# Attention scores computed as four quarters of the array, and the narrow layer's weighing moved beside the wide one's, in a four-layer cross-attention kernel

## The chip, the cores and the metric

The kernel runs on one core of a Trainium2 chip. The metric is the device time of one execution in microseconds (us); lower is better.

## The reference

The input x is 16 batches of 128 tokens with 128 channels, the context is 16 batches of 128 tokens with 256 channels, all in fp32. Four cross-attention layers follow one another, in the order wide, wide, narrow, wide.

```
wide layer (16 heads of 64), three times:
  q = x @ Wq ; k = ctx @ Wk ; v = ctx @ Wv
  logits = q k^T / 8 + col_bias          # col_bias: -20 * (1 - mask) on the columns of four tokens
  out = softmax(logits) @ v
  x = out @ Wo + bo + x
narrow layer (16 q heads of 8, 4 k/v heads, each shared by 4 q heads), once:
  xn = x / sqrt(mean(x^2) + eps) * w
  q = xn @ wq ; k = ctx @ wk ; v = ctx @ wv
  x = x + softmax(q k^T / sqrt(8)) @ v @ wo
```

## The kernel before, in words

**Tiling.** A wide layer is cut into 4 groups of 4 batches (512 tokens), so there are 12 wide groups ("ws" 0 to 11), each with 8 pairs of heads: 96 pairs. The narrow layer is cut into 8 groups ("ng") of 2 batches, each with 4 repeats of q heads. Work goes by slots. A slot is one 128x512 block of scores: a wide pair has two (one for each head, 192 in all), a narrow repeat has two (one for each batch, 64 in all). `slot_table` writes the order: 256 slots, and from slot 100 to slot 225 two wide slots and two narrow ones take turns. In this document "the mixed stage" is that stretch, four slots in it (one pair and one repeat) are a period, and four periods (one narrow group) a cycle.

**Products.** [...] Projections (k, q, v of the wide layers, and nk, nq, nv, ny of the narrow one) are split in a high and a low fp32r part and take three products each (`three`, L531 to L533): 512 columns each for a wide piece, and k and v have two steps of contraction, so 6 instructions, q and y have 3. They go to a ring of three banks `ps_p`, in the order in which `numbered` counts the pieces: a piece waits until the piece three before it has been copied out (`wait_bank`, the semaphores `used`). y accumulates in `ps_y`. The scores of a pair are plain fp32 products of 64 rows by 128 columns, 8 of them, one for each batch and head (L639); the heads h=0 and h=1 use rows 0 to 63 and 64 to 127 and different banks. The weighing of a wide pair (L680) is 8 fp32 products of 128 rows by 64 columns, that of a narrow repeat (L687) 8 of 128 rows by 32 columns. Each fp32 product shows in the trace as two loads and two matmuls. Both kinds of weighing write the same single bank `ps_o` (`ORING` is 1), so each waits until the one before has been copied out (`o_lo`).

**A slot's way.** After the scores, VectorE (DVE) adds the bias and takes the row minimum (`minima`, wide) or the maximum (`maxima`, narrow); ScalarE (ACT) computes the exponentials with their sums (`exps`, L854); DVE takes the reciprocal; GpSimd (POOL) multiplies (`norm`, L480); DVE transposes 32x32 blocks (`turn`, L1031); SyncE (SP) writes the block to HBM and reads it back crossed into `probsT`, a ring of `PTR` = 6 slots. `OLAG` = 7 slots after a unit's second score block PE weighs it, 9 slots after in the mixed stage (`weigh_at`). For wide units ACT and DVE copy the result as high and low parts (`o_upper`, `o_lower`), and `y_piece` follows two slots later; for narrow ones DVE adds it to `no_sum`.

**Order.** Each engine walks the slots in order; the tables `UNITS` (weighings) and `PIECES` (projections and the rest) say in which slot PE issues what. In a slot PE issues first the scores, then weighings, then pieces. All engines are in order, so a wait holds what stands behind it. Wide scores of slot n wait until the exponentials of slot n-2 are done, because there are three score banks.

**The narrow k.** Each narrow k head has its own 32 partitions. `nk` is a zeroed block of 4 x 256 columns, of which partition group h holds the head's values in column block h only. ACT takes a high part for some rows (`nk_upper`), and DVE fills the four pieces with four instructions of 32 x 256 (`nk_lower`, L964).

**The start.** The bias of the wide layers is one product of small rows that DVE makes; PE issues it right after the first scores, ahead of that slot's k and v pieces (L702), and waits there for the rows.

## Time and profile before

| what | value |
|---|---|
| three runs, median (lowest to highest) | 747.03 us (746.17 to 749.65) |
| profiled execution, time | 746.86 us |
| profiled execution, span | 745.0 us |
| granted clock of TensorE, mean | 0.993 |
| busy share PE / weight loads / DVE / ACT / POOL | 96% / 76% / 74% / 82% / 48% |
| from HBM, to HBM | 79.22 MB, 67.11 MB |

The span is the time from the first to the last instruction of the profiled execution; the execution's own time is 1.9 us more. A matmul's busy time overlaps that of the next, so the distance from one start to the next tells more than the duration. Wide pairs alone stand at 6.43 us each from about 68 us to 305 us of the span; the mixed stage reaches from about 340 us to 630 us; three blocks of pairs alone follow, to the end.

### The profile page before, as it was taken

The page shows a single profiled execution, that of the slowest core. Times are in us where ns is not written, and L with a number is a line of the kernel's source. Part 1 is how long each engine was busy: PE and PEld are TensorE (multiplying, and loading weights), DVE is VectorE, ACT ScalarE, POOL GpSimd, SP SyncE. Part 2 cuts the span into 40 slices and gives each one's busy share as a digit, 9 for nine tenths or more (in the row PEclk, how much of TensorE's full clock was granted, in tenths as well). Part 3 has the DMA queues.
Part 4 walks back from the last instruction along what each step waited for, and adds up shares of the span by engine and source line. Part 5 has one row for each costly group of instructions (what it writes and reads, how often), then busy time and mean ns, then how long its engine had stood idle before and what let it go on. Part 6 is the DMA issues. An engine that isn't in the chain of part 4 may idle for free.

```text
span 745.0 us, 19122 instructions
## 1 busy us (share of the span) xinstructions
PE 712.2 (96%) x5733; PEld 564.4 (76%) x5733; DVE 554.1 (74%) x2563; ACT 614.6 (82%) x2547; POOL 359.8 (48%) x436
## 2 busy tenths in 40 slices
PE   7989999999999999999999999999999999899996
PEld 6767877777777787877777786778787777677774
DVE  6466676676766766667898988898989898667673
ACT  4897887877988877778899999999999999677782
POOL 5563543433555433344456676847565555333331
PEclk8999999999999999999999999999999999999999
DMA  6394665555667555554677798868777777655543
GB/s 221 96 271 156 191 192 171 177 174 166 207 216 227 169 168 172 162 164 148 209 231 235 219 281 235 258 215 249 227 234 230 234 233 227 193 164 176 161 152 113
DMA packets 182774, 147.60 MB, mean 198 GB/s; under 512 B 13616, under 2 KB 145808, under 8 KB 182672
## 3 DMA queue, kind: packets, MB, share of 16 engines
q1 hardware_dynamic: 182016, 146.33, 63.6%
q8 instruction: 46, 0.75, 0.5%
q14 instruction: 56, 0.46, 0.2%
q10 hardware_dynamic: 656, 0.06, 0.1%
HBM read 79.22 MB, written 67.11 MB: 196 GB/s over the span
## 4 chain that ended last, share of the span: by engine, by line
PE 67%; DVE 15%; issue 8%; ACT 3%; POOL 3%; DMA 2%; SPq 1%; ACTq 0%; POOLq 0%
PE ps_p L531 12%; PE ps_p L533 11%; PE ps_p L532 11%; PE ps_o L680 10%; PE ps_s L639 10%; PE ps_y L531 4%; DVE probs L1031 4%; DVE ps_s L1014 3%; PE ps_y L533 2%; PE ps_y L532 2%; ACT probs L854 2%; DVE o_hl L1042 2%; PE ps_s L650 2%; DVE nmax L1014 2%; PE ps_o L687 2%
## 5 line engine op out<-in xcount | busy, mean ns | idle before, releaser
L854 ACT ACTIVATE probs<-ps_s,nmax 128x128 f32<-128x128 f32 x1024 | 366.8, 387 | 97.9 <-DVE nmax L1014 92.9
L480 POOL TENSOR_TENSOR probs<-probs,rden 128x512 f32<-128x512 f32 x252 | 262.7, 1043 | 351.9 <-DVE rden L1025 350.4
L1014 DVE CUSTOM_DVE_ANT_0 ps_s<-ps_s,bias 128x128 f32<-128x128 f32 x768 | 200.0, 324 | 114.1 <-issue 114.1
L854 ACT ACTIVATION_READ_ACCUMULATOR probs<-ps_s,nmax 128x1 f32 x1024 | 230.7, 225 | 0.0
L1031 DVE STREAM_TRANSPOSE probs<-probs 128x512 f32<-128x512 f32 x252 | 174.9, 694 | 3.4 <-POOL probs L480 3.2
L639 PEld LDWEIGHTS ps_s<-k_sb,q_sb 64*128 64x128 f32 x1536 | 93.2, 187 | 33.9 <-ACT probs L854 23.5
L680 PE MATMUL ps_o<-probsT,v_sb 128*64 128x128 f32 x1504 | 102.8, 279 | 12.9 <-DMA probsT<-blocks 7.3
L639 PE MATMUL ps_s<-k_sb,q_sb 64*128 64x128 f32 x1536 | 111.6, 285 | 1.7 <-ACT probs L854 1.2
L1014 DVE DVE_READ_ACCUMULATOR2_ANT nmax<- 128x1 f32 x768 | 110.5, 144 | 0.0
L680 PEld LDWEIGHTS ps_o<-probsT,v_sb 128*64 128x64 f32 x1504 | 80.5, 136 | 30.3 <-issue 14.8
L1042 DVE TENSOR_TENSOR o_hl<-ps_o,o_hl 128x512 fp32r<-128x512 f32 x94 | 64.7, 688 | 23.9 <-ACT o_hl L828 23.4
L531 PE MATMUL ps_p<-c_hl,w_hl 128*128 128x512 f32 x192 | 78.9, 411 | 2.9 <-DVE nk L964 2.8
L531 PE MATMUL ps_p<-w_hl,c_hl 128*128 128x512 f32 x192 | 76.2, 397 | 0.0
L532 PE MATMUL ps_p<-c_hl,w_hl 128*128 128x512 f32 x192 | 75.5, 393 | 0.0
L532 PE MATMUL ps_p<-w_hl,c_hl 128*128 128x512 f32 x192 | 75.4, 393 | 0.0
L533 PE MATMUL ps_p<-c_hl,w_hl 128*128 128x512 f32 x192 | 75.3, 392 | 0.0
L533 PE MATMUL ps_p<-w_hl,c_hl 128*128 128x512 f32 x192 | 75.3, 392 | 0.0
L785 ACT ACTIVATE k_sb<-ps_p 128x512 f32<-128x512 f32 x96 | 62.0, 645 | 3.7 <-PE ps_p L533 3.7
L790 ACT ACTIVATE q_sb<-ps_p 128x512 f32<-128x512 f32 x96 | 60.5, 630 | 3.4 <-PE ps_p L533 3.4
L797 ACT ACTIVATE v_sb<-ps_p 128x512 f32<-128x512 f32 x96 | 61.5, 640 | 0.0
L1020 DVE TENSOR_REDUCE nmax<-ps_s 128x4 f32<-128x512 f32 x64 | 43.6, 681 | 23.7 <-PE ps_s L650 23.4
L828 ACT ACTIVATE o_hl<-ps_o 128x512 fp32r<-128x512 f32 x94 | 57.9, 616 | 3.6 <-PE ps_o L680 2.4
(126 smaller groups left out, 1106.1 us busy)
## 6 DMA issues: line engine op xcount, KB each, us to landing
blocks<-probs SPq DMA_DIRECT2D x252, 256.0 KB, 2.5
probsT<-blocks SPq DMA_DIRECT2D x504, 128.0 KB, 2.8
raw<-in_raws SPq DMA_DIRECT2D x28, 256.0 KB, 3.9
raw<-in_raws SPq DMA_DIRECT2D x24, 192.0 KB, 3.1
xT<-in_x SPq DMA_DIRECT2D x4, 256.0 KB, 4.6
out_x<-xT SPq DMA_DIRECT2D x4, 256.0 KB, 3.5
v_sb<-in_rows ACTq DMA_DIRECT2D x1, 49.5 KB, 3.1
tok_i<-in_tokens ACTq DMA_DIRECT2D x1, 1.5 KB, 2.6
```

Source lines behind the costliest of these rows:

```text
L480: pool.tensor_tensor(p, p, rden[:, n % 4, :].unsqueeze(1).unsqueeze(3).to_broadcast([P, NB32, 4, BL]), ALU.mult).then_inc(norm_done, 1)
L531: pe.matmul(out_ap, a_h, b_l, start=first, stop=False, skip_group_check=True)
L532: pe.matmul(out_ap, a_l, b_h, start=False, stop=False, skip_group_check=True)
L533: return pe.matmul(out_ap, a_h, b_h, start=False, stop=last, skip_group_check=True)
L639: mm = pe.matmul(ps_s[(n + h) % SRING][:, tok(b)], q_sb[part, p % 2, tok(b)], k_sb[part, p % 2, tok(b)], start=True, stop=True)
L680: mm = pe.matmul(ps[h * HD:(h + 1) * HD, tok(b)].rearrange("p (i q) -> p i q", i=NB32), v_sb[:, p // 4, b, at:at + HD], probsT[:, (first + ...
L785: sign_used(act.activation(k_sb[:, p % 2, :], bank_of("k", ws, p)[:, :], ACT.Copy), "k", ws, p)
L797: sign_used(act.activation(v_sb[:, i // GB, i % GB, :], bank_of("v", ws, i)[:, :], ACT.Copy), "v", ws, i)
L854: last = act.activation(dst, src, ACT.Exp, scale=scale, bias=nmax[:, n % 4, j:j + 1], accum_out=den[:, n % 4, j:j + 1])
L1014: last = dve.tensor_tensor_reduce(sc, sc, bias[:, layer, :], 1.0, FAR, ALU.add, ALU.min, nmax[:, n % 4, j:j + 1])
L1031: dve.transpose(p, p).then_inc(turned, 1)
L1042: dve.tensor_tensor(o_hl[:, p % 2, 1, :], o_bank(kind, s, p)[:, :], o_hl[:, p % 2, 0, :].bitcast(F32), ALU.subtract).then_inc(o_lo, 1)
```

## The change

- The scores of a wide pair are cut in quarters: for each batch and head two products of 64 rows by 64 columns (the first and the second 64 queries), which write partitions 0 to 63 and 64 to 127 of the head's bank. 16 products in place of 8, in the order batch, head, half.
- The narrow weighing is now a piece, "no", in the ring of the projections' banks `ps_p`, and comes first among the pieces of its slot. `ps_o` serves wide units alone.
- In the mixed stage a wide unit is weighed 11 slots after its scores in place of 9, so that both weighings fall in the slot of the next wide scores: scores, wide weighing, narrow weighing. Before, the narrow one stood there and the wide one two slots later, behind narrow scores. y moves by two slots with it.
- `probsT` has 8 slots in place of 6.
- `nk_lower` is one DVE instruction of 128 x 256 to a new tile `nk_lo`; POOL then spreads it with one multiplication of 128 x 4 x 256 by a mask of flags (`nk_spread`), one slot later than DVE. POOL no longer clears `nk` at the start. The narrow scores wait for POOL (`nk_ready`).
- PE issues the bias product at the end of slot 0, behind that slot's v and k pieces.

```diff
-PR, PTR, DR = 8, 6, 8
+PR, PTR, DR = 8, 8, 8
...
-    return n + OLAG + (2 if AT["n", 0, 0, 0] <= n < AT["n", NG - 1, 2, 0] else 0)
+    if kind == "n":
+        return n + OLAG + (2 if n < AT["n", NG - 1, 2, 0] else 0)
+
+    return n + OLAG + (4 if AT["n", 0, 0, 0] <= n < AT["n", NG - 1, 0, 0] else 2 if AT["n", NG - 1, 0, 0] <= n <
+                       AT["n", NG - 1, 2, 0] else 0)
...
     for ng in range(NG):
+        for r in range(REP):
+            found.setdefault(weigh_at("n", ng, r), []).insert(0, ("no", ng, r))
...
-NTH = numbered(("k", "q", "v", "mean", "spread", "nk", "nq", "nv", "ny", "t"))
+NTH = numbered(("k", "q", "v", "mean", "spread", "nk", "nq", "nv", "no", "ny", "t"))
...
                 if u >= PTR // 2:
-                    sp.wait_ge(o_ready, O_NTH[SLOTS[2 * u - PTR][:3]] + 1)
+                    kind, s, p, _ = SLOTS[2 * u - PTR]
+                    if kind == "w":
+                        sp.wait_ge(o_ready, O_NTH[kind, s, p] + 1)
+                    else:
+                        wait_made(sp, "no", s, p)
...
-            pool.memset(nk[:, :, :, :].bitcast(F32), 0.0).then_inc(cleared, 1)
...
+            def nk_spread(ng):
+
+                wait_used(pool, "nk", ng)
+                if ng > 1:
+                    pool.wait_ge(scores_ready, AT["n", ng - 2, REP - 1, 1] + 1)
+                elif ng == 0:
+                    pool.wait_ge(columns_loaded, 16 * 3)
+                shape = [P, KV, NT]
+                pool.tensor_tensor(nk[:, ng % 2, :, :], nk_lo[:, :].bitcast(F32).unsqueeze(1).to_broadcast(shape),
+                                   flags_sb[:, 2:2 + KV].unsqueeze(2).to_broadcast(shape), ALU.mult)\
+                    .then_inc(nk_ready, 1)
...
+                for piece in PIECES.get(n - 2, ()):
+                    if piece[0] == "nk":
+                        nk_spread(piece[1])
...
+            def score(n, h, b, c, keys=T):
+
+                p = SLOTS[n][2]
+                part, at = slice(h * HD, (h + 1) * HD), b * T + c * HD
+                return pe.matmul(ps_s[(n + h) % SRING][c * HD:(c + 1) * HD, b * T:b * T + keys],
+                                 q_sb[part, p % 2, at:at + HD], k_sb[part, p % 2, b * T:b * T + keys], start=True,
+                                 stop=True)
+
             def wide_scores(n):
...
+                wait_scorable(n)
                 for b in range(GB):
                     for h in range(2):
-                        part = slice(h * HD, (h + 1) * HD)
-                        mm = pe.matmul(ps_s[(n + h) % SRING][:, tok(b)], q_sb[part, p % 2, tok(b)],
-                                       k_sb[part, p % 2, tok(b)], start=True, stop=True)
+                        for c in range(2):
+                            mm = score(n, h, b, c)
                         if b == GB - 1:
                             mm.then_inc(scores_ready, 1)
...
                 if b == 0:
-                    wait_used(pe, "nk", ng)
+                    pe.wait_ge(nk_ready, ng + 1)
                     wait_used(pe, "nq", ng, r // 2)
...
+            def no_piece(ng, r):
+                first = AT["n", ng, r, 0]
+                wait_bank(pe, "no", ng, r)
+                wait_crossed(pe, first // 2)
+                wait_used(pe, "nv", ng)
+                ps = bank_of("no", ng, r)
+                for b in range(NB):
+                    for h in range(KV):
+                        mm = pe.matmul(ps[32 * h:32 * h + 32, tok(b)].rearrange("p (i q) -> p i q", i=NB32),
+                                       nv[:, b, h, VPAD - RD * r:VPAD - RD * r + 32],
+                                       probsT[:, (first + b) % PTR, :, h, :], start=True, stop=True)
+                mm.then_inc(made, 1)
...
                 if n == 0:
                     wide_scores(0)
-                    pe.wait_ge(ident_ready, 3)
-                    pe.wait_ge(rows_ready, WIDE)
-                    pe.matmul(ps_y[:, 0:WIDE * T], alpha[:, :], sel[:, :, :].rearrange("p l t -> p (l t)"), start=True,
-                              stop=True).then_inc(bias_made, 1)
...
+                if n == 0:
+                    pe.wait_ge(ident_ready, 3)
+                    pe.wait_ge(rows_ready, WIDE)
+                    pe.matmul(ps_y[:, 0:WIDE * T], alpha[:, :], sel[:, :, :].rearrange("p l t -> p (l t)"), start=True,
+                              stop=True).then_inc(bias_made, 1)
...
             def nk_lower(ng):
                 dve.wait_ge(nh_hi, NH_NTH["nk", ng] + 1)
-                if ng > 1:
-                    dve.wait_ge(scores_ready, AT["n", ng - 2, REP - 1, 1] + 1)
-                for h in range(KV):
-                    part = slice(32 * h, 32 * h + 32)
-                    last = dve.tensor_tensor(nk[part, ng % 2, h, :], bank_of("nk", ng)[part, 0:NT],
-                                             nh[part, 0:NT].bitcast(F32), ALU.subtract)
-                sign_used(last, "nk", ng)
+                wait(dve, nk_ready, ng)
+                sign_used(dve.tensor_tensor(nk_lo[:, :], bank_of("nk", ng)[:, 0:NT], nh[:, 0:NT].bitcast(F32),
+                                            ALU.subtract), "nk", ng)
...
+            def n_sum(ng, r):
+                wait_made(dve, "no", ng, r)
+                o = bank_of("no", ng, r)[:, 0:NT]
+                if r == 0:
+                    wait(dve, no_lo, ng)
+                    sign_used(dve.tensor_copy(no_sum[:, :], o), "no", ng, r)
+                else:
+                    wait_used(dve, "no", ng, r - 1)
+                    sign_used(dve.tensor_tensor(no_sum[:, :], o, no_sum[:, :], ALU.add), "no", ng, r)
```

## Rows read from the trace of the kernel before

**Rows 1.** The page: granted clock in 40 slices, in tenths.

```profile
PEclk8999999999999999999999999999999999999999
```

**Rows 2.** Stretches: us; busy PE, loads, DVE, ACT, POOL (instructions); clock, DMA share, GB/s.

```profile
100.00:200.00 100.00, 100.00 (x789) 79.91 (x790) 66.55 (x367) 79.66 (x322) 39.23 (x38) 1.00 0.57 178
370.00:610.00 240.00, 231.11 (x2014) 181.78 (x2013) 217.09 (x855) 225.86 (x990) 148.52 (x209) 1.00 0.78 236
```

**Rows 3.** PE's timeline, a pair alone: start, us, engine, line, tile, shape, count.

```profile
99.87 1.16 PE L639 MATMUL ps_s<-k_sb,q_sb 64*128 64x128 f32 x16
100.96 1.09 PE L680 MATMUL ps_o<-probsT,v_sb 128*64 128x128 f32 x16
101.98 0.50 PE L531 MATMUL ps_y<-o_hl,wo_hl 128*128 128x512 f32 x1
102.32 0.39 PE L532 MATMUL ps_y<-o_hl,wo_hl 128*128 128x512 f32 x1
102.55 0.39 PE L533 MATMUL ps_y<-o_hl,wo_hl 128*128 128x512 f32 x1
...
106.29 0.38 PE L639 MATMUL ps_s<-k_sb,q_sb 64*128 64x128 f32 x2
```

**Rows 4.** PE's timeline, one cycle of the mixed stage; in brackets idle time.

```profile
515.61 1.16 PE L639 MATMUL ps_s<-k_sb,q_sb 64*128 64x128 f32 x16
516.70 0.65 PE L687 MATMUL ps_o<-probsT,nv 128*32 128x128 f32 x16
517.28 0.50 PE L531 MATMUL ps_y<-o_hl,wo_hl 128*128 128x512 f32 x1
...
520.86 0.39 PE L650 MATMUL ps_s<-nk,nq 128*128 128x512 f32 x1
521.18 1.09 PE L680 MATMUL ps_o<-probsT,v_sb 128*64 128x128 f32 x16
522.59 0.50 PE L531 MATMUL ps_p<-c_hl,w_hl 128*128 128x512 f32 x1 [0.31 <-DVE nk L964]
...
537.84 0.39 PE L650 MATMUL ps_s<-nk,nq 128*128 128x512 f32 x1
538.82 1.09 PE L680 MATMUL ps_o<-probsT,v_sb 128*64 128x128 f32 x16 [0.59 <-issue]
...
552.25 0.38 PE L639 MATMUL ps_s<-k_sb,q_sb 64*128 64x128 f32 x2
```

**Rows 5.** Waits, whole span: who waited for whom, us in total, times, longest.

```profile
PEld ps_s L639 <- ACT probs L854: 23.5, 62, 1.0
...
ACT nh L812 <- DVE nk L964: 4.3, 7, 0.6
...
PE ps_p L531 <- DVE nk L964: 3.8, 8, 1.0
```

**Rows 6.** Groups by line and shape: busy us, mean ns of one, idle before.

```profile
L964 DVE TENSOR_TENSOR nk<-ps_p,nh 32x256 fp32r<-32x256 f32 x32 | 13.1, 410 | 0.3
L1052 DVE TENSOR_TENSOR no_sum<-ps_o,no_sum 128x256 f32<-128x256 f32 x24 | 9.8, 409 | 1.1 <-PE ps_o L687 0.8 <-issue 0.3
L480 POOL TENSOR_TENSOR probs<-probs,rden 128x512 f32<-128x512 f32 x252 | 262.7, 1043 | 351.9 <-DVE rden L1025 350.4
L470 POOL TENSOR_TENSOR w_hl<-raw,w_hl 128x512 fp32r<-128x512 f32 x12 | 15.5, 1291 | 0.3
```

**Rows 7.** Timeline of PE at the start.

```profile
15.62 0.66 PE L702 MATMUL ps_y<-nq 96*128 96x384 f32 x1 [3.39 <-DVE nq L940]
16.08 0.63 PE L531 MATMUL ps_p<-w_hl,c_hl 128*128 128x512 f32 x1
...
21.20 0.49 PE L531 MATMUL ps_p<-w_hl,c_hl 128*128 128x512 f32 x1
...
24.81 1.16 PE L639 MATMUL ps_s<-k_sb,q_sb 64*128 64x128 f32 x16
```

**Rows 8.** Timeline of ACT at the start.

```profile
19.54 0.61 ACT L797 ACTIVATE v_sb<-ps_p 128x512 f32<-128x512 f32 x1
```

More of the change, by code:

```diff
@@ L142, in unit_table @@
     for kind, s, p, h in SLOTS:
-        if h == 1:
+        if kind == "w" and h == 1:
             found.setdefault(weigh_at(kind, s, p), []).append((kind, s, p))
@@ L261, in build_program @@
         nh = sb("nh", [P, 512], F32R)
+        nk_lo = sb("nk_lo", [P, NT], F32R)
         nv = sb("nv", [P, NB, KV, 2 * VPAD + RD])
@@ L668, in weigh @@
                     pe.wait_ge(exp_done, NS - SRING + 1)
-                if kind == "w" and s == WS - 1 and p > PAIRS - 3:
+                if s == WS - 1 and p > PAIRS - 3:
                     wait(pe, o_lo, O_NTH[kind, s, p - 2] + 1)
@@ L673, in weigh @@
                 ps = o_bank(kind, s, p)
-                if kind == "w":
-                    for b in range(GB):
-                        if p % 4 == 0:
-                            wait_used(pe, "v", s, GB * (p // 4) + b)
-                        for h in range(2):
-                            at = (2 * (p % 4) + h) * HD
-                            mm = pe.matmul(ps[h * HD:(h + 1) * HD, tok(b)].rearrange("p (i q) -> p i q", i=NB32),
-                                           v_sb[:, p // 4, b, at:at + HD], probsT[:, (first + h) % PTR, :, b, :],
-                                           start=True, stop=True)
-                else:
-                    wait_used(pe, "nv", s)
-                    for b in range(NB):
-                        for h in range(KV):
-                            mm = pe.matmul(ps[32 * h:32 * h + 32, tok(b)].rearrange("p (i q) -> p i q", i=NB32),
-                                           nv[:, b, h, VPAD - RD * p:VPAD - RD * p + 32],
-                                           probsT[:, (first + b) % PTR, :, h, :],
-                                           start=True, stop=True)
@@ L691, in weigh @@
-                mm.then_inc(o_ready, 1)
+                for b in range(GB):
+                    if p % 4 == 0:
+                        wait_used(pe, "v", s, GB * (p // 4) + b)
+                    for h in range(2):
+                        at = (2 * (p % 4) + h) * HD
+                        mm = pe.matmul(ps[h * HD:(h + 1) * HD, tok(b)].rearrange("p (i q) -> p i q", i=NB32),
+                                       v_sb[:, p // 4, b, at:at + HD], probsT[:, (first + h) % PTR, :, b, :],
+                                       start=True, stop=True)
@@ L734, in _ @@
                         nv_piece(*of)
+                    elif what == "no":
+                        no_piece(*of)
                     elif what == "mean":
@@ L817, in nv_copy @@
                 if ng:
-                    act.wait_ge(o_ready, O_NTH["n", ng - 1, REP - 1] + 1)
+                    wait_made(act, "no", ng - 1, REP - 1)
                 else:
-                    act.wait_ge(cleared, 2)
+                    act.wait_ge(cleared, 1)
                 sign_used(act.activation(nv[:, :, :, VPAD:VPAD + RD], bank_of("nv", ng)[:, 0:NB * KV * RD]
@@ L858, in _ @@
             for n in range(FIRST - 5, LAST):
-                for kind, s, p in UNITS.get(n - 1, ()):
-                    if kind == "w":
-                        o_upper(s, p)
+                for _, s, p in UNITS.get(n - 1, ()):
+                    o_upper(s, p)
                 if n in NSUM:
@@ L959, in nk_lower @@
                 dve.wait_ge(nh_hi, NH_NTH["nk", ng] + 1)
-                if ng > 1:
-                    dve.wait_ge(scores_ready, AT["n", ng - 2, REP - 1, 1] + 1)
-                for h in range(KV):
-                    part = slice(32 * h, 32 * h + 32)
-                    last = dve.tensor_tensor(nk[part, ng % 2, h, :], bank_of("nk", ng)[part, 0:NT],
-                                             nh[part, 0:NT].bitcast(F32), ALU.subtract)
-                sign_used(last, "nk", ng)
+                wait(dve, nk_ready, ng)
+                sign_used(dve.tensor_tensor(nk_lo[:, :], bank_of("nk", ng)[:, 0:NT], nh[:, 0:NT].bitcast(F32),
+                                            ALU.subtract), "nk", ng)
             def nq_lower(ng, i):
@@ L1079, in _ @@
                         n_update(*of)
+                    elif what == "no":
+                        n_sum(*of)
                 for unit in UNITS.get(n - 1, ()):
@@ L1137 @@
         flags[p, 1] = p % 32 // RD % 2
+        flags[p, 2 + p // 32] = 1.0
     wk, wq, wv, wo = (stacked(name) for name in ("Wk", "Wq", "Wv", "Wo"))
```

31 lines of the change are left out of this document (10 added, 21 removed).

## The prediction

> **What bounds the kernel now.** I read the page's granted clock first, then busy time by stretches, then PE's timeline of one pair and of one cycle, and last the waits. The clock is at its upper level nearly everywhere [rows 1], so the distance from start to start on PE tells what a group costs. Where pairs stand alone, PE's records leave no gap in 100 us, while DVE is busy for 67 us and ACT for 80 [rows 2]: PE alone sets the end there, and whatever shortens a pair's row of matmuls shortens the kernel. In the mixed stage PE is busy for 231 of 240 us, but ACT for 226, DVE for 217 and POOL for 149 [rows 2]. Records of ACT and DVE overlap their neighbours, so these shares are upper bounds. Still, PE and ACT are close together: a gain on PE there is not passed on whole. The profiled execution took 746.86 us with a span of 745.0, 1.9 us around it; the median of the runs is 747.03, so the sum can be read against either.
>
> **Quarters.** The scores of a pair take 100.96 - 99.87 = 1.09 us, the wide weighing 101.98 - 100.96 = 1.02 us [rows 3]. Both have 16 records of 128 columns, two at a time: the scores side by side on two halves of the rows, the weighing on two halves of the columns. The narrow weighing has 16 such records, four at a time, and takes 517.28 - 516.70 = 0.58 us [rows 4]. From 1.02 to 0.58 the steps fall from 8 to 4, so a step is 0.44 / 4 = 0.11 us, and 0.58 - 0.44 = 0.14 us are entry and way out. Quarters have 32 records. If four run at a time they are 8 steps with 64 columns of weights each, as in the wide weighing: 8 x 0.11 + 0.14 = 1.02 us. That is 0.07 less than now for each of 96 pairs, 6.7 us. What makes the present form dearer is that its weights have 128 columns. No row shows rows and columns halved at once. Bounds: at the low end of the cost the way out into the weighing falls away too, as both forms are then 64 columns wide (priced under switches, 8.6 us more); at the high end only two of four overlap, 16 steps and 1.90 us (a rival below). I take 1.02, since four at a time already run on the columns and two at a time on the rows, which are the two directions that are combined.
>
> **Switches of form.** A block of full 128x128 products that follows small ones loses time in its first step: 102.32 - 101.98 = 0.34 us against 102.55 - 102.32 = 0.23, so 0.11 [rows 3]. The first narrow scores ahead of a weighing take 521.18 - 520.86 = 0.32 against 0.23, so 0.09 on the way in [rows 4]. Before, a period has scores, narrow weighing, full products, narrow scores, wide weighing, full products. The change puts the wide weighing between the scores and the narrow weighing, where one switch small to small is added (0.09) while the wide weighing's own way in (0.09), its after-effect (0.11), and its way out into full ones (0.09) go: 0.20 us for each of 32 periods, 6.4 us.
> The Trainium skill says in "TensorEngine Tiling (Array Packing)", section Key Properties, that a change of the tiling mode, not of the tile alone, drains TensorE. Rows and columns both count in that mode, so by it quarters followed by the wide weighing still drain, and 0.09 is paid at each such place; the trace agrees as far as it shows 0.09 to 0.11 at each change of form [rows 3, 4]. If width alone decided, the sum would come out 8.6 us lower.
>
> **Waits of the wide weighing.** The one bank of the weighings makes it wait for DVE's addition of the narrow unit: 538.82 - 537.84 = 0.98 us, 0.66 more than the 0.32 without a wait, once in a cycle [rows 4]. With the banks parted and four slots between wide weighings it goes: 8 x 0.66 = 5.3 us. What is late next is the bank of the ring: the narrow weighing takes one of three. Mostly three pieces lie between it and the next user of its bank, but in the slot with nk the first nq piece is that user, and it then waits until DVE has done two minima and the addition. The addition itself takes 0.41 us [rows 6]. I put 0 to 0.5 us for each of 8 cycles, and take 0.2: 1.6 us back. Behind that nq stand the next narrow scores, and DVE's maximum waits for those.
>
> **The narrow k.** Now DVE spends 4 x 0.41 = 1.64 us, afterwards one instruction of 128 x 256 from PSUM, 0.41 us by its neighbour in shape; PE waited 3.8 us in all at 8 places for it, and ACT 4.3 at 7 [rows 5, 6]. DVE is 1.2 us faster for each of 8 groups, which is more than the longest of these waits (1.0). So the 3.8 us on PE go. POOL gets one instruction with 1024 columns: twice the cost of 512, between 2 x 1.04 and 2 x 1.29 = 2.1 to 2.6 us [rows 6], together 17 to 21 us. It stands ahead of the normalisation of its slot. POOL is busy for 149 of 240 us [rows 2], and rises to about 69%; behind it the next normalisation, DVE's block transpose one slot later and the write by SP wait. A slot is 36.64 / 16 = 2.3 us long (552.25 - 515.61) [rows 4], a normalisation takes 1.04, so 1.3 us of the 2.1 to 2.6 fit in the same slot and the transpose has a slot more to spare. The narrow scores that need the result come four slots after it. I price it at 0 (0 to 1 us a group). The cleared `nk` that goes lies on POOL at the start ahead of work that waits for loads: 0.
>
> **The ring of 8.** It lets SP's crossing start where it waited for a unit three pairs back; with 11 slots of lag six slots would not do. 0 by itself, and 0 to -2 us.
>
> **The start.** PE waits 3.39 us for the rows of the bias; then v and k of slot 0 take 21.20 - 16.08 = 5.12 us, 0.43 each, at the lower clock (1.2 GHz), where others take 0.23 [rows 3, 7]. Afterwards they stand in the wait, still at the upper clock, 12 x 0.23 = 2.8 us, and the bias goes out at 15.6 as before, since its rows set it. The next v follows at about 16.1 in place of 21.2. It doesn't help by 5 us: q of slot 1 needs the bank that ACT frees after the first exponentials, and those wait for the bias. ACT starts that copy at 19.54 [rows 8] and it ends at 20.1. From there q and k (9 matmuls, 2.1 us) reach the second scores at 22.3 in place of 24.81 [rows 7]. If the clock falls in the new gap of some 2.5 us, these nine take 3.9 and it is 24.0. So 0.8 to 2.5; later waits for the first crossings can take it back (0). I take 1.5.
>
> **Sum.** Quarters 6.7, switches 6.4, bank wait 5.3 - 1.6 = 3.7, nk 3.8, start 1.5. The three middle ones, 13.9 us, lie in the stage where ACT has work for up to 226 of 240 us. A cycle's four periods would go from 36.6 to 36.6 - 13.9/8 - 4 x 0.07 = 34.6 us, and ACT's share of a cycle is 36.6 x 226/240 = 34.5 at most. ACT also wins 4.3 us that it waited for nk. That fits only just, and I give back 2 us for periods that the exponentials end. Total: 6.7 + 13.9 + 1.5 - 2.0 = 20.1 us, 746.9 - 20.1 = 726.8. I say 727.
>
> **Rivals.**
> *The mixed stage is bound by ACT and the score banks.* Wide scores wait for the exponentials two slots back. If these end each period now, PE's 10 us of switches and bank waits turn into waits, and only what shortens DVE and ACT stays (nk, 3.8). For it: ACT's 226 of 240 [rows 2], and the weight loads of the scores waited 23.5 us at 62 places for the exponentials [rows 5]. Against it: loads run ahead of the matmuls, so most of that is hidden, and the rows of the cycle show PE held by DVE and by issue, not by ACT [rows 4]. 747 - 6.7 - 3.8 - 1 = 735.5, say 736.
> *No drain between equal widths.* 96 x 0.09 = 8.6 more: 718. For it only that both are 64 columns wide; against it that each change of form seen has its price.
> *Quarters overlap by two.* If of the four tiles two share a path (both halves of the queries read the same rows of k at the same time), the scores take 16 steps: 16 x 0.11 + 0.14 = 1.90 us, 0.81 more than now, 96 x 0.81 = 78 us. With the other gains of 13: 747 + 78 - 13 = 812. It decides from the point where the group of scores takes 1.09 + 13.4/96 = 1.23 us, 1.4 steps over what I expect. Against it: the narrow weighing feeds four different streams of 128 rows at once without loss.
> *The ring of three is too short.* Should the narrow weighing's bank cost 0.6 us in each of 32 periods, 19 us, all is taken up: 746. Against it: three pieces with 1 us and more of PE's work lie between in most slots.
>
> **How the numbers follow.** The forecast 0.67 (its own range 720 to 734), bound by ACT 0.16, no drain 0.06, overlap by two 0.07, the ring 0.04. Less than 0.5% (3.7 us) is what a measurement of this kernel can't tell from no change. Faster: 0.67 + 0.16 + 0.06 = 0.89; same 0.04; slower 0.07. The range that leaves out no more than two in ten: 718 to 737, with both unknown costs but the overlap in it.
>
> **What would show it.** In the profile after, a group of scores has 32 records and 1.02 us to the weighing (1.90 by the rival of two); pairs alone stand at 6.36 us in place of 6.43. In the mixed stage a cycle takes about 34.8 us; the weighings stand behind one another, no row has DVE's nk as releaser, and if ACT binds, the idle time ahead of wide scores is released by its exponentials. POOL shows 8 instructions of 2.1 to 2.6 us. At the start the second scores stand at 22 to 24. The forecast is wrong if the quarters' group is over 1.1 us, or if the cycle stays above 35.8.

## The result and the profile after

The changed kernel takes 727.75 us (median of four runs, 727.08 to 730.14) against 746.6 of the kernel before beside it: a ratio of 0.9746, 95% interval 0.9717 to 0.9775. The forecast was 727. The profiled execution has a span of 725.5 us against 745.0, so 19.5 us are to be found in the traces.

Part of that goes along with TensorE's granted clock; whether the change itself raises it, no run parts. In the runs timed beside the experiments, the kernel before takes 742.4 to 745.8 us in its 11 runs with a mean granted clock of 0.995 or 0.997, and 749.0 to 751.2 in its 13 runs at 0.986. The three runs of the kernel after at 0.995 to 0.998 take 727.1 to 728.2. At about the same clock the gain is thus some 16 us of the 19. The two profiled executions differ in the same way: before has 6.8 us at the lower level (1.2 GHz) ahead of its second scores, after has none there.

This is the page after: span, busy time and the groups in order of cost (busy us, mean ns of one, idle time before and its releaser).

```profile
span 725.5 us, 22183 instructions
...
PE 699.9 (96%) x7269; PEld 549.5 (76%) x7269; DVE 544.1 (75%) x2539; ACT 611.1 (84%) x2547; POOL 372.1 (51%) x443
...
L664 PE MATMUL ps_s<-k_sb,q_sb 64*64 64x128 f32 x3072 | 106.0, 275 | 2.1 <-ACT q_sb L830 1.0
```

The same stretch of pairs alone and a whole cycle, by windows (columns as in [rows 2]):

```profile
100.00:200.00 100.00, 100.00 (x1050) 78.73 (x1049) 67.60 (x362) 80.88 (x323) 41.03 (x39) 1.00 0.58 181
501.91:537.41 35.50, 34.91 (x377) 27.68 (x376) 32.22 (x130) 33.83 (x152) 22.90 (x33) 1.00 0.78 241
```

And a pair alone on PE's timeline:

```profile
127.70 1.10 PE L664 MATMUL ps_s<-k_sb,q_sb 64*64 64x128 f32 x32
128.74 1.09 PE L714 MATMUL ps_o<-probsT,v_sb 128*64 128x128 f32 x16
```

PE is still without a gap where pairs stand alone, and the quarters' 32 records take 128.74 - 127.70 = 1.04 us to the weighing (1.03 in most pairs) where the halves took 1.09 [rows 3]. The cycle takes 35.50 us in place of 36.64 [rows 4], and PE is busy for 98% of it. The switches of form can be read off PE's timeline of that cycle:

```profile
502.94 1.09 PE L714 MATMUL ps_o<-probsT,v_sb 128*64 128x128 f32 x16
503.97 0.65 PE L727 MATMUL ps_p<-probsT,nv 128*32 128x128 f32 x16
504.54 0.39 PE L555 MATMUL ps_p<-c_hl,nw_hl 128*128 128x256 f32 x1
...
507.43 0.39 PE L685 MATMUL ps_s<-nk,nq 128*128 128x512 f32 x1
507.66 0.40 PE L555 MATMUL ps_y<-o_hl,wo_hl 128*128 128x512 f32 x1
507.89 0.40 PE L556 MATMUL ps_y<-o_hl,wo_hl 128*128 128x512 f32 x1
```

The first narrow scores, which had a weighing behind them and took 0.32 us, take 0.23 (507.66 - 507.43), and the full product behind them takes 0.23 in place of the 0.34 it took behind a weighing. The wide weighing still takes 1.03 us to the narrow one, and the narrow one 0.57. That is the prediction's 0.09 + 0.11 = 0.20 us a period. To see where the rest is I lay the starts of the same scores side by side. Slots are numbered as in the kernel's table, and the numbers are distances on PE's timeline:

| from slot to slot | what lies there | before | after | gain |
|---|---|---|---|---|
| start to 2 | loads, rows of the bias | 24.81 | 22.26 | 2.6 |
| 2 to 12 | first crossings | 30.07 | 29.05 | 1.0 |
| 12 to 96 | pairs alone (42) | 270.76 | 268.21 | 2.6 |
| 96 to 110 | first narrow k, entry to the mixed stage | 40.60 | 38.18 | 2.4 |
| 110 to 222 | mixed stage, 7 cycles | 258.37 | 249.74 | 8.6 |
| 222 to 232 | its end | 30.06 | 28.26 | 1.8 |
| 232 to the end | pairs alone, last pairs | 90.33 | 89.77 | 0.6 |

In the cycle the forecast was 34.8. One place shows a wait about as long as what is missing. PE's timeline in the third period:

```profile
523.33 0.39 PE L557 MATMUL ps_p<-w_hl,c_hl 128*128 128x512 f32 x1
523.57 0.39 PE L685 MATMUL ps_s<-nk,nq 128*128 128x512 f32 x1
524.49 0.50 PE L555 MATMUL ps_y<-o_hl,wo_hl 128*128 128x512 f32 x1 [0.54 <-DVE o_hl L1076]
```

From the narrow scores to the `y` product it is 0.92 us where 0.23 is usual: 0.69 us are lost to the low part of the wide output, which DVE delivers late. That is the size of the wait for the output bank that went (0.66 us; before, `PE ps_o L680 <- issue: 4.2, 6, 1.3` in the same stretch of waits). The waits from 357 to 600 us have it as their largest entries (us in total, times, longest):

```profile
PE ps_y L555 <- DVE o_hl L1076: 5.5, 7, 1.4
...
PEld ps_y L555 <- DVE o_hl L1076: 9.2, 10, 1.8
```

And at the end of the stage, before and after, the waits from 622 to 650 us and from 607 to 636 us:

```profile
PEld ps_o L687 <- issue: 3.2, 1, 3.2
PE ps_o L687 <- issue: 3.0, 1, 3.0
```

```profile
PE ps_o L714 <- DVE o_hl L1076: 0.9, 1, 0.9
```

Before, the narrow weighing of slot 228 stood 3.0 us behind the wide one for the only output bank; that went. A smaller wait of 0.9 us came at slot 224, where two wide weighings now stand two slots apart. The period of slot 228 went from 9.35 to 6.30 us, and the one of slot 222 from 8.30 to 9.65.

### The profile page after: what moved, and what is told of

It is laid out like the page before. It is cut to its first block, busy times and chain, and to the rows that moved or that the text cites. A ratio compares the mean times of both kernels' runs of the same rounds, so it can differ in the third digit from the quotient of the medians.

```text
span 725.5 us, 22183 instructions
## 1 busy us (share of the span) xinstructions
PE 699.9 (96%) x7269; PEld 549.5 (76%) x7269; DVE 544.1 (75%) x2539; ACT 611.1 (84%) x2547; POOL 372.1 (51%) x443
## 4 chain that ended last, share of the span: by engine, by line
PE 65%; DVE 14%; ACT 9%; issue 7%; DMA 2%; POOL 1%; SPq 1%; ACTq 0%
PE ps_p L555 12%; PE ps_p L556 11%; PE ps_p L557 11%; PE ps_o L714 10%; PE ps_s L664 9%; ACT probs L894 6%; PE ps_y L555 4%; DVE probs L1066 3%; DVE ps_s L1049 3%; PE ps_y L557 2%; PE ps_y L556 2%; DVE o_hl L1076 2%; DVE nmax L1049 1%; DMA probsT<-blocks 1%; PE ps_s L685 1%
## 5 line engine op out<-in xcount | busy, mean ns | idle before, releaser
L894 ACT ACTIVATION_READ_ACCUMULATOR probs<-ps_s,nmax 128x1 f32 x1024 | 237.7, 233 | 0.0
L664 PEld LDWEIGHTS ps_s<-k_sb,q_sb 64*64 64x64 f32 x3072 | 82.8, 132 | 34.8 <-ACT probs L894 22.9
L1049 DVE DVE_READ_ACCUMULATOR2_ANT nmax<- 128x1 f32 x768 | 108.2, 141 | 0.0
L664 PE MATMUL ps_s<-k_sb,q_sb 64*64 64x128 f32 x3072 | 106.0, 275 | 2.1 <-ACT q_sb L830 1.0
L555 PE MATMUL ps_p<-c_hl,w_hl 128*128 128x512 f32 x192 | 75.6, 394 | 0.7 <-ACT v_sb L837 0.4
L556 PE MATMUL ps_p<-c_hl,w_hl 128*128 128x512 f32 x192 | 74.9, 390 | 0.0
L557 PE MATMUL ps_p<-c_hl,w_hl 128*128 128x512 f32 x192 | 74.8, 390 | 0.0
```

What stands on the lines that cost most here:

```text
L555: pe.matmul(out_ap, a_h, b_l, start=first, stop=False, skip_group_check=True)
L556: pe.matmul(out_ap, a_l, b_h, start=False, stop=False, skip_group_check=True)
L557: return pe.matmul(out_ap, a_h, b_h, start=False, stop=last, skip_group_check=True)
L664: return pe.matmul(ps_s[(n + h) % SRING][c * HD:(c + 1) * HD, b * T:b * T + keys], q_sb[part, p % 2, at:at + HD], k_sb[part, p % 2, b * T: ...
L894: last = act.activation(dst, src, ACT.Exp, scale=scale, bias=nmax[:, n % 4, j:j + 1], accum_out=den[:, n % 4, j:j + 1])
L1049: last = dve.tensor_tensor_reduce(sc, sc, bias[:, layer, :], 1.0, FAR, ALU.add, ALU.min, nmax[:, n % 4, j:j + 1])
```

## The experiments

All twelve were timed beside the kernel before, whose median wandered between 745.6 and 749.0 from one comparison to the next; so the ratios are compared, and for single stretches the traces. The span and the distances are those of each kernel's one profiled execution, so a difference of some tenths of a microsecond in them can be chance. "K" is the spread narrow k without its clearing, "Q" the quarters, "M" the moves: narrow outputs in the projections' banks, both weighings behind the same scores, bias product later.

| kernel | ratio [95%] | span | start to 2 | low clock in it | 110 to 222 |
|---|---|---|---|---|---|
| before | 1 | 745.0 | 24.81 | 6.8 | 258.4 |
| after (ring, K, Q, M) | 0.975 [0.972, 0.978] | 725.5 | 22.26 | 0 | 249.7 |
| ring alone | 0.998 [0.996, 1.001] | 743.9 | 24.59 | 3.4 | 258.4 |
| K alone | 0.993 [0.990, 0.996] | 738.2 | 24.09 | 3.4 | 254.5 |
| ring, M | 0.996 [0.993, 0.999] | 742.1 | 23.70 | 2.0 | 259.0 |
| ring, M, Q | 0.990 [0.987, 0.994] | 739.1 | 24.57 | 3.0 | 258.0 |
| ring, M, K | 0.984 [0.978, 0.991] | 732.5 | 21.83 | 0 | 251.8 |
| ring, K, Q | 0.983 [0.979, 0.986] | 734.5 | 24.32 | 3.4 | 253.9 |
| after, bias first | 0.977 [0.972, 0.983] | 725.5 | 22.14 | 3.4 | 249.9 |
| after, weighings apart | 0.981 [0.977, 0.986] | 731.5 | 21.39 | 0 | 255.8 |
| after, y a slot later | 0.988 [0.982, 0.993] | 736.9 | 22.18 | 0 | 260.8 |
| after, y behind k | 0.988 [0.981, 0.994] | 736.4 | 22.39 | 0 | 259.7 |
| after, low part first | 0.984 [0.981, 0.987] | 733.8 | 23.01 | 3.4 | 256.5 |
| after, two quarters in turn | 1.033 [1.030, 1.037] | 768.6 | 23.09 | 1.9 | 262.2 |

**Halves again (ring, M, K).**

```diff
-                        for c in range(2):
-                            mm = score(n, h, b, c)
+                        mm = pe.matmul(ps_s[(n + h) % SRING][:, tok(b)], q_sb[part, p % 2, tok(b)],
+                                       k_sb[part, p % 2, tok(b)], start=True, stop=True)
```

> The changed kernel with the wide scores in halves again (8 products of 64 rows by 128 columns). Theory (the quarters' whole gain is their shorter group of scores, 0.06 us for each of 96 pairs): 5.8 us slower than the changed kernel, span 731.3, pairs alone at 6.43 us, cycle of the mixed stage longer by about 4 x 0.06. Rival (the quarters also let the score banks come free earlier or later and so move waits in the mixed stage): the difference leaves 5 to 7 us.

Pairs alone stand at 6.43 us again, against 6.37. From slot 2 to slot 254 this kernel is 6.6 us behind the one after, 0.9 of them at one crossing near slot 102 that ran longer. The end adds 0.9 more, where the clock was low for 6.8 us and not for 3.4. So the quarters are worth about 6 us, close to their term in the sum (6.7) and to 96 x 0.06 = 5.8.

**y a slot later.** One added to `y_at` in the mixed stage.

> The changed kernel with y one slot later in the mixed stage (three slots behind the wide weighing, in place of two). Theory: in the changed kernel y reaches PE before DVE has made its low part (PE waited 5.5 us for it at 7 places there), a wait that took the place of the wide weighing's wait for its bank; one slot later it is gone, a cycle goes from 35.5 to about 34.9 us and the span from 725.5 to about 721. Rival (the exponentials end the periods in any case, the wait only stands where another would): the span stays within 1.5 us of 725.5, and the loads of the scores wait longer for ScalarE.

The wait for DVE's low part is gone, and the stretch is 11.1 us longer. Waits from 357 to 600 us:

```profile
PE ps_s L665 <- ACT probs L895: 5.8, 7, 1.1
PE ps_p L556 <- ACT v_sb L838: 3.9, 6, 1.1
```

PE now waits for ACT, before the scores (exponentials) and for a projection's bank (the copy of v), and twice its clock went to the lower level for 3.4 us (at 428.6 and 578.8 us). The theory fell: y's wait can't simply be moved.

**Weighings apart.** The narrow outputs stay in the projections' banks, the wide weighing goes back to where it was:

```diff
-    return n + OLAG + (4 if AT["n", 0, 0, 0] <= n < AT["n", NG - 1, 0, 0] else 2 if AT["n", NG - 1, 0, 0] <= n <
-                       AT["n", NG - 1, 2, 0] else 0)
+    return n + OLAG + (2 if AT["n", 0, 0, 0] <= n < AT["n", NG - 1, 2, 0] else 0)
```

> The changed kernel with the narrow weighing in the projections' banks, but the wide weighing 9 slots after its scores in the mixed stage as before, so that it stands behind narrow scores again and apart from the narrow one. Theory (it is the changes of form that the joint place saves, 0.2 us a period, and the own bank that takes the bank wait away): 32 x 0.2 = 6 us slower from the forms, but y's wait of 5.5 us goes too, as y is two slots behind a weighing that stands in the narrow slots: 724 to 732. Rival (the own bank is worth nothing and all gain in the mixed stage is the joint place): over 735.

The cycle is 36.29 us against 35.50: the common place is worth 0.79 us a cycle, and the prediction's switches were 4 x 0.20 = 0.80. The size agrees, but the run does not show the term by itself. The wide weighing also lies two slots earlier here, y's wait for DVE is gone and another has come, for the exponentials:

```profile
PE ps_s L663 <- ACT probs L893: 4.3, 6, 1.2
```

The four periods of the cycle differ from the kernel after by +0.59, +0.13, -0.11 and +0.18 us, not by 0.20 each. What shows the switches is PE's timeline above.

**Bias first.** The bias product ahead of slot 0's pieces, as before.

> The changed kernel with the bias product ahead of slot 0's pieces, as before. Theory (the start's gain of 2.6 us at the second scores is kept to the end): span 728.1, second scores at 24.8 us. Rival (later waits for crossings, of which one is 1.1 us shorter in the changed kernel, take part of it back or depend on it): span 725.5 to 727, or 729 and more if the shorter wait at 43 to 52 us hangs on the early start.

The theory (second scores at 24.8 us, span 728.1) fell: the span is the same 725.5 us. Without the move the second scores stand at 22.14 us, with it at 22.26. PE's timeline at the start, first of this kernel and then of the one after:

```profile
14.14 0.66 PE L741 MATMUL ps_y<-nq 96*128 96x384 f32 x1 [2.59 <-DVE nq L978]
14.59 0.63 PE L555 MATMUL ps_p<-w_hl,c_hl 128*128 128x512 f32 x1
```

```profile
15.65 0.41 PE L781 MATMUL ps_y<-nq 96*128 96x384 f32 x1 [0.37 <-DVE nq L979]
...
19.98 0.50 PE L555 MATMUL ps_p<-xs,w_hl 128*128 128x512 f32 x1 [2.53 <-ACT v_sb L837]
```

The move takes the wait from in front of the bias product (2.59 us to 0.37) and it comes back behind it (2.53 us for ACT's copy of v).

**Ring alone.** `PTR` 8 in the kernel before.

> The kernel before with one change: the ring of turned weights holds 8 slots instead of 6; everything else, with its halves and its order, is as before. Theory (the ring is what shortened the waits at slots 10, 102 and 150, where the kernel after waits about 1 us less for a transfer into the ring than the kernel before): these three gains of 1.0 to 1.1 us come with the ring alone, so the end falls by 2.5 to 3.3 us, to about 743.5, and the mixed cycle stays at 36.6 us. Rival (these gains came from the move of the weighings, which leaves the transfers longer): nothing falls at slots 102 and 150, and the end stays within 0.7 us of before. The 3 us at slot 228 wait for a single output bank, so both expect that wait still there.

The period of slot 10 goes from 8.28 to 7.31 us, of which 0.7 are left at slot 12, and nothing changes anywhere else, at slots 102 and 150 neither: the ring gives the first crossing and no more. In the times it can't be told from nothing (0.996 to 1.001).

**Narrow k in four instructions (ring, M, Q).** `nk_lower` as in the kernel before, with the clearing, without the spread.

> The kernel after, with the low part of the narrow k written again by four instructions of DVE and no spread by GpSimd, and with GpSimd's clearing of that buffer back at the start. Theory: each of the 8 narrow groups loses the 0.45 us that the prediction put on it, so about 3.8 us in all, the mixed cycle goes from 35.5 to 36.0 and the end from 725.5 to about 729; the first wait for the narrow k at slot 96 comes back (1.3 us). For the start there are two theories: if the clearing of the buffer is what put the second group of scores at 24.8 us in the kernel before, it goes there again from 22.3 (2.5 us more on the end, 731.5); if it is only where the chip's clock rose, it stays within 0.5 us of 22.3. Rival for the narrow k: its four instructions lie in DVE's slack now that other waits rule the cycle, and the end stays within 1 us of 725.5.

Undoing K costs not 0.45 but 1.13 us a cycle in its period (8.85 to 9.98) and 1.3 at slot 96. The stretch is 8.3 us longer, 258.0, hardly less than the 258.4 of before although scores and weighings have their new form. The waits from 357 to 600 us, first of this kernel, then of the one before:

```profile
PEld ps_p L553 <- DVE nk L1003: 8.9, 7, 1.3
PE ps_p L553 <- DVE nk L1003: 6.0, 7, 1.0
```

```profile
PE ps_p L531 <- DVE nk L964: 2.8, 7, 1.0
```

The first product of nq waits 6.0 us in place of 2.8 for the same four instructions. A narrow output now takes one of the three projection banks in that slot and its sum stands on DVE ahead of the narrow k; that this is the reason is argued from the table of pieces, the doubled wait is shown.

**Two quarters in turn.** The same eight quarters, all for the first 64 output rows, then all for the others:

```diff
-                for b in range(GB):
-                    for h in range(2):
-                        for c in range(2):
+                for c in range(2):
+                    for b in range(GB):
+                        for h in range(2):
```

> The kernel after, with the eight quarters of a group of scores in another order: the first four products all go to the first 64 output rows, the last four to the other 64, so that neighbours in time use only two quarters of the array in turn instead of four. It measures the rival of the prediction by which quarters overlap only two at a time. If four distinct quarters in turn are what makes the group of scores 1.03 us long, this group takes about 1.75 to 1.95 us (16 products of 0.11 us each with two in flight), and over 96 pairs the end goes up by 70 to 85 us less what other waits absorb, to 780 to 810. Rival (the products go one behind the other at the rate of their columns in either order, and only the weights' loads matter): the group stays within 0.1 us of 1.03 and the end within 5 us of 725.5.

```profile
129.43 1.59 PE L664 MATMUL ps_s<-k_sb,q_sb 64*64 64x128 f32 x32
130.95 1.09 PE L714 MATMUL ps_o<-probsT,v_sb 128*64 128x128 f32 x16
```

The group takes 1.52 us in place of 1.04, the pair 6.87, and the kernel is slower than the one before. So the order of the loops alone decides 0.48 us of the group. That four different quarters run at once in the first order is what the prediction's count of steps says (8 x 0.11 + 0.14 = 1.02 us); two at a time would be 16 steps and 1.90 by that count, and the run has 1.52. The Trainium skill says in "TensorEngine Tiling (Array Packing)", section Key Properties, that different tiles load and multiply in parallel; the traces agree with 0.48 us between two and four in turn. So the step of 0.11 us does not hold for two in turn: 1.90 us in the rival and 1.75 to 1.95 in the expectation were both too high.

**Low part first.** DVE takes the wide output's low part ahead of the narrow sum of the same slot.

```diff
-                    elif what == "no":
-                        n_sum(*of)
                 for unit in UNITS.get(n - 1, ()):
                     o_lower(*unit)
+                for piece in PIECES.get(n - 1, ()):
+                    if piece[0] == "no":
+                        n_sum(*piece[1:])
```

> The kernel after, with one change of order on DVE: in each slot the low part of a wide output is now taken ahead of the sum of the narrow outputs, not behind it. Theory (the y products wait for this low part, 0.7 us in one period of four and 0.1 to 0.3 in others, 9.2 + 5.5 us over 243 us of trace, part of it hidden by the weights' loads): the low part comes 0.25 to 0.35 us earlier where both stand in one slot, and the mixed cycle falls from 35.5 by 0.2 to 0.4 us, the end by 1.5 to 3 us. Rival (the two stand in different slots, or DVE waits there for ACT's high part and not behind its own sum): the wait and the cycle stay as they are, the end within 0.7 us of 725.5.

Both theories missed: 6.7 us more in the stretch. The waits from 357 to 600 us:

```profile
PE ps_y L555 <- DVE o_hl L1076: 4.9, 6, 1.4
PE ps_p L555 <- DVE no_sum L1084: 3.1, 7, 0.8
```

y's wait hardly shrinks, and the narrow sum, now late, frees the projections' bank late: in the period of the narrow k that costs 0.7 us (8.85 to 9.52).

**K alone.** The whole of K on the kernel before.

> The kernel before with one part of the change alone: the low part of the narrow k by one instruction of DVE, its spread by GpSimd, and no clearing of the spread buffer at the start. Two things are read from it apart. At the start: the three kernels with the clearing (1.9 us of GpSimd) begin their second group of scores at 24.6 to 24.8 us, the six without at 21.4 to 23.1; theory: it is the clearing, so it begins here at 21.5 to 23.1 (1.7 to 3.3 us gained); rival (the moved bias product or the order of the pieces does it): 24.6 to 24.8 as before. In the mixed stage: undoing this part on the kernel after cost 1.1 us a cycle, where the prediction put 0.45. Theory (a narrow output now waits for the same banks as the products behind the narrow k, so that part became worth more by the other one): here the cycle falls from 36.64 by only 0.3 to 0.5 us. Rival (the part was mis-sized from the start): it falls by 0.9 to 1.2. The first wait at slot 96 goes in both (1.3 us). End: 738 to 742 by the theories, down to 735 by the second rival.

The cycle falls by 0.36 us (36.28) and slot 96 by 1.2, as its theory had it: K alone is worth 3.9 us in the stretch, and 8.3 on top of M and Q. The start is not explained by the clearing: 24.09 us without it. At slot 102 PE stood still for 2.0 us for a crossing, and behind that its clock was low for 3.4 us. The period there takes 12.50 us in place of 10.61 in the kernel before, which waited 1.7 us at that place without a low stretch; so 0.3 of the 1.9 us is the longer wait and some 1.6 are left for the clock (columns as in [rows 2]):

```profile
348.00:350.00 2.00, 0.16 (x2) 0.16 (x4) 2.00 (x5) 1.93 (x10) 1.44 (x6) 1.00 0.93 310
350.00:354.70 4.70, 4.70 (x26) 3.72 (x25) 0.07 (x1) 1.53 (x7) 1.39 (x5) 0.64 0.69 201
```

**y behind k, and slot 224 put to 226.** In the mixed stage y stands last in its slot, and one wide weighing goes two slots later.

```diff
+    for n in range(AT["n", 0, 0, 0], AT["n", NG - 1, 0, 0]):
+        found.get(n, []).sort(key=lambda piece: piece[0] == "y")
```

> The kernel after with two changes of place, which the trace shows apart. In the mixed stage the y products stand behind the k products of their slot, not ahead of them. Theory (the 0.69 us after the third period's narrow scores is the y product at the head of the queue, waiting for DVE's low part with 1.4 us of ready k products behind it): the wait goes and the cycle falls from 35.5 to 34.8 or 34.9 us, over 7 cycles 4 to 5 us. Rival (as when y was put a whole slot later: what comes late then is ACT's exp or copy): the cycle stays at 35.5 or rises by up to 0.5. At slot 224 the last wide weighing of its row is put to slot 226, out of reach of the one at 222, whose bank it waits for: the periods of slots 222 and 226 together fall from 15.6 by 0.8 to 1.3 us. End by both theories: 719.5 to 721.5; by the rival 724 to 728.

The wait for DVE's low part is gone from the list of waits, but only every other third period gets shorter for it (8.25 to 7.79 us, the others stay at 8.39), and the first and the fourth rise by 0.5 each. The two periods with a low stretch of the clock, again behind waits of 1.1 to 1.2 us for ACT, are 5.3 us longer together. The period of slot 222 falls by 1.1 us, those of 226 and 228 rise by 1.0. Neither change gives a better kernel.

**Ring and M.**

> The kernel after with halves in place of quarters and the narrow k in DVE's four instructions with the clearing at the start: what is left of the change is the ring of 8, the narrow outputs in the projections' banks, both weighings behind the same scores, and the bias product later. Theory (in the mixed stage the move pays only together with the shorter narrow k: with four instructions the trace had 36.66 us a cycle although the scores were quarters): the cycle is 36.7 to 37.0 us, no better than before's 36.64, the pair alone 6.43, the second scores at 24.6; ahead of before only by the ring (0.9), the crossings at slots 102 and 150 (about 1 us) and slot 228 (3 us), so the end is 740 to 743. Rival (the parts add up as the prediction had them): the cycle is 35.3 to 35.8 and the end 732 to 735.

The cycle is 36.84 us: as the theory had it, M alone gives the mixed stage nothing (0.6 us lost in the stretch). It keeps its 3 us at slot 228.

**Ring, K and Q, without M.**

> The kernel before with quarters, the spread narrow k (without the clearing) and the ring of 8, but no weighing moved: narrow outputs still in the output banks, the two weighings behind different groups of scores, and the bias product at its old place. So it is the kernel after less its moves. In the stretch from slot 110 to slot 222 the traces have: before 258.4 us, narrow k alone 254.5, moves alone 259.0, moves and quarters 258.0, moves and narrow k 251.8, all three 249.7. Theory (the moves pay only behind the shorter narrow k, where they are worth 259.0 - 258.4 against it alone but 254.5 - 251.8 = 2.7 with it): here 254.5 less quarters' 1.8 to 2.0 gives 252.5 to 252.9 us, a cycle near 36.0; slot 228 keeps its wait of 3 us, slot 222 its short period of 8.3. End about 732 us in the profile. Rival (with narrow k and quarters the stretch is at its limit of TensorE and the moves are worth nothing): 249.7 to 250.3 us, a cycle of 35.5, and the end near 729. Second rival (quarters gain nothing where another wait rules the cycle): 254.0 to 254.6 us, 36.2 a cycle, end near 734.

The stretch is 253.9 us, between the theory (252.5 to 252.9) and its second rival (254.0 to 254.6), nearest to the latter. Without the moves quarters gain 0.1 us a cycle (36.18 against 36.28 with K alone), as PE then waits for the output bank all the same:

```profile
PE ps_o L699 <- issue: 5.0, 6, 1.3
```

On top of K and Q the moves are worth 253.86 - 249.74 = 4.1 us there, and at slot 228 the old wait is back:

```profile
632.66 0.65 PE L706 MATMUL ps_o<-probsT,nv 128*32 128x128 f32 x16 [2.97 <-issue]
```

## Why the forecast came out, by its own steps

The sum was 20.1 us, the traces have 19.5. Laid on the stretches of the table, the prediction had 1.5 us ahead of the first pairs alone (measured 3.6), 60 x 0.07 = 4.2 in the pairs alone (3.1), and 11.9 + 36 x 0.07 = 14.4 from slot 96 to slot 232 (12.8). The total agrees better than the parts, and that is partly luck: the 1.1 and 1.6 us that the pairs alone and the mixed stage fell short were made up by 2.1 us more ahead of slot 12, where the mechanism that it gave for the start did not hold.

*Quarters, 6.7 us: right, a little less in size.* The group takes 1.03 to 1.04 us (1.02 forecast), and a pair alone 6.37 in place of 6.43: 0.06 us for each of 96 pairs, 5.8 in all.

*Switches 6.4, waits of the wide weighing 3.7, narrow k 3.8: each near its own size in the kernel after, wrong as the worth of a part by itself.* The 0.20 us a period for the switches stands in PE's timeline. PE no longer waits for the output bank or for the narrow k in the stretch from 357 to 600 us, and the wait for the ring's bank is 0.8 us there, once, inside the 0 to 0.5 us a cycle. But the terms are not independent. From slot 110 to 222 the moves without K gave -0.6 us, K alone 3.9, and both 6.6; with Q the three gave 8.6, while no two of them gave more than 6.6. The prediction put "0 to 0.5 us for each of 8 cycles" on the bank behind nk, took 0.2, and counted K's 3.8 beside it as if each stood alone. That failed, though the whole hides it. The moves were to bring 0.80 + 0.66 - 0.20 = 1.26 us a cycle, 8.8 over seven. With four instructions for the narrow k the wait for nk grew by 3.2 us (2.8 to 6.0) and that for y's low part took 4.9, together 8.1: most of it (read in "ring, M, Q"; "ring, M" has 5.9 and 4.8). With K the first of the two is gone, and the moves pay. So K is worth 3.9 us alone and 8.3 on top of the rest.

*The wait that was to go.* The 0.66 us wait for the output bank went, and 0.69 us of waiting for DVE's low part came in the same cycle, which no step named. In size that is the 0.7 between the cycle of 34.8 forecast and the 35.50 measured; no run took this wait away without bringing another, so that it alone makes the difference is argued and not shown. This is the step of the mixed stage that failed: the prediction followed the bank forward to its next user, but not the wide output to its next reader, though y stays two slots behind a weighing that itself moved by two. The 2.0 us given back for ACT stood for a cause that was not the one. PE waits for ACT's exponentials for 0.3 us there in the kernel after. ACT does bind when PE's order is another: with y later and with y behind k the releasers of the waits are ACT's exponentials and copy of v, with the weighings apart the exponentials. The kernel after stands 35.5 us a cycle with 34.9 of PE busy, and each of four rearrangements tried was slower; for the weighings apart the intervals of the ratios overlap a little, while the runs themselves do not (732.3 to 733.5 us against 727.1 to 730.1).

*The start, 1.5 us: the mechanism fell.* 2.6 us were gained, but with the bias product first the span is the same to 0.1 us. What sets the second scores among these kernels is not settled. The five kernels whose trace has no low clock ahead of them have them at 21.4 to 22.4 us, the eight with 1.9 to 3.4 us of it at 22.1 to 24.6, the one with 6.8 at 24.8. The clearing on POOL goes partly along with it (23.7 to 24.8 with it, 21.4 to 24.3 without). One execution each doesn't part the two. So the 2.6 us may be the clock's as well as the change's, and they are most of what the gain at equal clock (16 us) lacks to 19.5.

*The ring, 0 to -2: in bounds.* It gave 0.7 us up to slot 12, at one crossing near slot 10.

*Not foreseen:* the 3.0 us bank wait at slot 228, which the moves end; it lay in the trace of before as a single row and would have added to the sum. Against it stand 1.35 us more in the period of slot 222. With a period at slot 102 that is 1.0 us shorter (of the wait for the crossing there, 0.8 us are left of 1.7), some 2.7 us came that no step named; they hid part of what the cycle fell short of.

*POOL's spread, priced at 0: right.* It is shorter than the 2.1 to 2.6 us bounded (1.90), and no engine waits for it in the stretch from 357 to 600 us of the kernel after; DVE's part is 0.38 us.

```profile
L531 POOL TENSOR_TENSOR nk<-nk_lo,flags_sb 128x1024 fp32r<-128x1024 f32 x7 | 13.3, 1898 | 0.0
```

*The rivals.* The ACT-bound stage (736), no drain (718), the overlap by two (812) and the short ring (746) did not come. Without a drain the group of scores ahead of the weighing would take 0.93 us, and it takes 1.03. The overlap by two, built as a run of its own, gives a ratio of 1.033, not 812 us: a step with two in turn was over-priced. The prediction also says that the point from which this rival decides, 1.23 us, lies 1.4 steps over what it expects; from 1.02 it is 0.21 / 0.11 = 1.9 steps. The ring of three is short enough to cost in other kernels of this record: with the narrow k in four instructions, and with the narrow sum taken late (3.1 us in 7 waits with the low part first).

## What to carry to other kernels

Where two edits touch the same ring of buffers, price them together: find the one wait that both change, and ask what each is worth without the other. When a unit of work is moved later, follow its result to its next reader as well as its buffer to its next user. And for small tiles the loop order is part of the tile's form: in this kernel quarters pay with four different tiles in turn (1.03 us a group against 1.09 for halves) and cost more than they bring with two (1.52).

## What the runs showed of the hardware that was not expected

The 16 quarter products of a group of scores, 32 records in the trace, take 1.03 us if four different tiles follow each other and 1.52 us if only two do. The halves (8 products, 16 records) take 1.09, so quarters with two tiles in turn are dearer than halves, but not twice as dear.

A stretch of low clock can follow a wait of PE, and costs time on top of it. With y a slot later, PE's granted clock was at the lower level (1.2 GHz) for 3.4 us right behind waits of 1.06 and 0.63 us; those two periods took 12.78 and 12.05 us, where two others at the same place in the cycle, with no low stretch, took 10.06. In the same trace a wait of 1.10 us at 468.8 us was followed by none. In the kernel with ring, K and Q the wait of 3.0 us at slot 228 was followed by 3.4 us at the lower level and the period took 10.89 us, while in the kernel before the same wait was followed by none, at 9.35. So the length of the wait does not tell in these traces whether a low stretch follows.

The kernel before has a spread of 8.8 us over the 49 runs timed beside the experiments (742.4 to 751.2), and nearly all of it goes along with the mean granted clock of the run (0.997 down to 0.986). Two kernels whose clocks differ are compared best at the same clock.
